# A graph network on one core: rings of four halves for gathered rows, and messages made with the output matrix as weights

### What is the reference?

```python
def gat_layer(feat, src, dst, W, a, gamma, beta):
    msg = feat @ W
    attn_src = msg @ a[:dh]
    attn_dst = msg @ a[dh:]
    scores = leaky_relu(attn_src[src] + attn_dst[dst], 0.2)
    e = exp(scores - scores.max())
    denom = segment_sum(e, dst) + 1e-10
    out = segment_sum(msg[src] * (e / denom[dst])[:, None], dst)
    return (out - out.mean(0)) * rsqrt(out.var(0) + 1e-5) * gamma + beta

x = concatenate([gat_layer(feat, src, dst, W_heads[h], ...) for h in range(8)], -1)   # 8 x 64 columns
x = gat_layer(x, src, dst, W_out, a_out, gamma_o, beta_o)                             # 512 -> 128
x = layernorm(feat + x + feat @ W_res + b_res)
# then two mean-aggregating layers (lin of the neighbours' mean + lin of the node) and a layer norm
```

### What was edited?

The buffers of gathered rows and of indices get four halves in both attention passes (the later passes stay at two). The loops go by trips of four halves, so a range's `lo` and `hi` are rounded outward to whole trips of two blocks. In the message stage the output matrix becomes the weights, and 500 nodes are the moving columns; the product has nodes in its columns, ScalarE adds the bias while copying it, TensorE transposes it, ScalarE copies it out again, and VectorE computes the two attention scores of each row, which before were two further columns of the product.

```diff
+RING = 4
+TRIPS = 2 * SB // RING
+def by_pairs(eng, first, lagged, second):
+    def round_(e, chunks, before):
+        for u in chunks[:1]:
+            first(e, u)
+        for u in before:
+            lagged(e - 2, u)
+        for u in chunks[1:]:
+            first(e, u)
+        for u in chunks:
+            second(e, u)
...
-        rows_all = sb("rows", [EP, 2 * TH * ROW0])
+        rows_all = sb("rows", [EP, RING * TH * ROW0])
-        idx = sb("idx", [EP, 2 * TH], I32)
+        idx = sb("idx", [EP, RING * TH], I32)
...
         def halves(eng, spec, lo, hi, nxt, front, main):
+            slots = spec["slots"]
             front(lo, 0, True)
             with eng.Fori(lo, hi) as b:
-                main(b, 0, lambda: front(b, 1, False))
+                for slot in range(slots - 1):
+                    main(b, slot, lambda: front(b, slot + 1, False))
+                ahead = next_trip(eng, spec, nxt, b)
+                main(b, slots - 1, lambda: front(ahead, 0, False))
...
-            eng.sem_inc(sums_ps, 2 * PAIRS)
+            eng.sem_inc(sums_ps, RING * PAIRS)
...
# lo and hi of the ranges, in trips of four halves: lo halved and rounded down, hi halved and rounded up
+            link(ts(lo, lo, -0.5, 0.5, ALU.add, ALU.mult))
+            link(ts(lh[:, 0:NS], lh[:, 0:NS], 0.5, 0.5, ALU.add, ALU.mult))
...
# message stage, ScalarE
+            def add_bias(e, u):
+                eng.wait_ge(S["mps"], e + (u + 3))
+                eng.wait_ge(S["tps"], e + (u + 1))
+                eng.activation(mT[u], psa[0:D, u, 0:CH], ACT.Identity, bias=bcol[:, 0:1]).then_inc(S["zt"], 1)
             def copy_rows(e, u):
...
+                eng.activation(rowb[:, u, :, 0:D], psa[0:NP_, 2 + u, 0:TC * D].rearrange("p (t n) -> p t n", t=TC),
+                               ACT.Copy).then_inc(S["row"], 1)
+            by_pairs(eng, lambda e, u: None, copy_rows, add_bias)
...
# message stage, TensorE
             def messages(e, u):
                 eng.wait_ge(S["nrm"], e + (u + 3))
+                eng.wait_ge(S["zt"], e + (u + 1))
+                for p in range(HP):
+                    last = eng.matmul(psa[0:D, u, 0:CH], wob[:, p, :], y1[:, u, p, :], start=(p == 0), stop=(p == HP - 1))
+                last.then_inc(S["mps"], 1)
+            def turn_messages(e, u):
+                eng.wait_ge(S["zt"], e + (u + 3))
                 eng.wait_ge(S["row"], e + (u + 1))
                 for t in range(TC):
-                    o = psa[0:NP_, 2 * u + t // 2, (t % 2) * (D + 2):(t % 2 + 1) * (D + 2)]
-                    for p in range(HP):
-                        eng.matmul(o, y1[:, u, p, t * NP_:(t + 1) * NP_], wob[:, p, :], start=(p == 0), stop=False)
-                    last = eng.matmul(o, ones[0:1, 0:NP_], brow[:, :], start=False, stop=True)
+                    last = eng.transpose(psa[0:NP_, 2 + u, t * D:(t + 1) * D], mT[u][:, t * NP_:(t + 1) * NP_], ident[:, :])
+                last.then_inc(S["tps"], 1)
+            by_pairs(eng, spread_again, turn_messages, messages)
...
# message stage, VectorE
+            def row_scores(e, u):
+                own = Links(eng, S["own"], (e + u) * 5)
+                eng.wait_ge(S["row"], e + (u + 3))
+                z = rowb[:, u, :, 0:D]
+                for r in range(2):
+                    last = tt(a_prod[r], z, ao_bc[:, r, :].unsqueeze(1).to_broadcast([NP_, TC, D]), ALU.mult)
...
+                for r in range(2):
+                    last = eng.tensor_reduce(nsc[:, ds((e + u) * TC, TC), r], a_prod[r], axis=AX, op=ALU.add)
...
+                own(ts(rowb[:, u, :, D], nsc[:, ds((e + u) * TC, TC), 0], 1.0, None, ALU.mult))
+                eng.sem_inc(S["scored"], 1)
+            by_pairs(eng, normalise_again, row_scores, lambda e, u: None)
```

More of the change, by code:

```diff
@@ L89, in by_chunk @@
         stage(NC - 1, 0)
+def by_pairs(eng, first, lagged, second):
[8 more added lines that the diff above has]
+            second(e, u)
+    round_(0, (0, 1), ())
+    with eng.Fori(1, NC // 2) as i:
+        round_(i * 2, (0, 1), (0, 1))
+    round_(NC // 2 * 2, range(NC % 2), (0, 1))
+    for u in range(NC % 2):
+        lagged(NC - 1, u)
 def by_four(eng, *stages):
@@ L172, in gnn_kernel @@
         lohi = sb("lohi", [1, 2 * NS + NV], I32)
-        rows_all = sb("rows", [EP, 2 * TH * ROW0])
-        rows = rows_all[:, :].rearrange("p (t k) -> p t k", t=2 * TH)
-        idx = sb("idx", [EP, 2 * TH], I32)
+        rows_all = sb("rows", [EP, RING * TH * ROW0])
+        rows = rows_all[:, :].rearrange("p (t k) -> p t k", t=RING * TH)
+        idx = sb("idx", [EP, RING * TH], I32)
         adw = sb("adw", [WIN, 2, PAIRS, 3 * K0], BF16)
@@ L218, in gnn_kernel @@
         bo = sb("bo", [128, 1])
-        brow = sb("brow", [1, D + 2])
+        bcol = sb("bcol", [D, 1])
         bres = sb("bres", [1, D])
@@ L352, in gnn_kernel @@
         h_src = [rows_all[0:NP_, u * (EP * GP // 2):(u + 1) * (EP * GP // 2)].bitcast(BF16) for u in range(2)]
-        oh_dst1 = sb("oh_dst1", [EP, GT, NP_], BF16)
+        ao_bc = rhs[0:NP_, 0, 0:2, 0:D]
+        a_prod = [rhs[0:NP_, 1, r * TC:(r + 1) * TC, 0:D] for r in range(2)]
+        mT = [stg[:, u, :] for u in range(2)]
+        oh_dst1 = rows_all[:, 2 * TH * ROW0:2 * TH * ROW0 + (GT * NP_ + 1) // 2].bitcast(BF16)[:, 0:GT * NP_].rearrange("p (g n) -> p g n", g=GT)
         oh_dst = [stg[:, :, :].rearrange("p b n -> p (b n)").bitcast(BF16)[:, 0:GT * NP_].rearrange("p (g n) -> p g n", g=GT),
-                  oh_dst1[:, :, :]]
+                  oh_dst1]
         lnst = sb("lnst", [NP_, 2, TC, 6])
@@ L390, in gnn_kernel @@
         bias_ps = sem("bias_ps")
-        bias_sb = sem("bias_sb")
-        idx_in = [sem(f"idx_in{i}") for i in range(2)]
-        rows_in = {p: [sem(f"rows_in_{p}{i}") for i in range(2)] for p in ("g0", "g1", "s0", "s1")}
+        idx_in = [sem(f"idx_in{i}") for i in range(RING)]
+        rows_in = {p: [sem(f"rows_in_{p}{i}") for i in range(n)] for p, n in (("g0", RING), ("g1", RING), ("s0", 2), ("s1", 2))}
         adw_in = [sem(f"adw_in{i}") for i in range(2)]
@@ L464, in node_ranges, with halves, next_trip, tile_at @@
             else:
-                rounds(0, WHOLE, 0, SB)
-        def halves(eng, lo, hi, nxt, front, main):
+                rounds(0, WHOLE, 0, TRIPS)
+        def halves(eng, spec, lo, hi, nxt, front, main):
+            slots = spec["slots"]
             front(lo, 0, True)
             with eng.Fori(lo, hi) as b:
-                main(b, 0, lambda: front(b, 1, False))
[L473 to L476, removed]
+                for slot in range(slots - 1):
+                    main(b, slot, lambda: front(b, slot + 1, False))
+                ahead = next_trip(eng, spec, nxt, b)
+                main(b, slots - 1, lambda: front(ahead, 0, False))
+        def next_trip(eng, spec, reg, b):
+            last = 2 * SB // spec["slots"] - 1
+            eng.reg_mov(reg, b + 1)
+            eng.reg_alu(reg, reg, last, ALU.min)
+            return eng.snap(reg, min_val=0, max_val=last)
+        def tile_at(spec, b, slot):
+            return b * (spec["slots"] * TH) + slot * TH
+        def pair_at(spec, b, slot):
+            return b * (spec["slots"] * PAIRS) + slot * PAIRS
+        def block_of(spec, b, slot):
+            return b * (spec["slots"] // 2) + slot // 2
         MAX_ROUNDS = NS * (SN // WIN + 1) + 3 * (N // WIN + 2)
@@ L488, in value @@
             return eng.snap(reg, min_val=1, max_val=most)
[L490 to L493, removed]
+        G0 = dict(name="g0", slots=RING, table=t_gat0, width=ROW0, heads=H, weighted=True, parts=True, window=win0_d, k=K0, cols=SN, count=True, dens=H)
+        G1 = dict(name="g1", slots=RING, table=t_gat1, width=ROW1, heads=1, weighted=True, parts=False, window=win1_d, k=K1, cols=N, count=True, dens=2, lists=True)
+        S0 = dict(name="s0", slots=2, table=t_sage0, width=D, heads=1, weighted=False, parts=False, cols=N, count=False, rest=True)
+        S1 = dict(name="s1", slots=2, table=t_sage1, width=D, heads=1, weighted=False, parts=False, cols=N, count=False, rest=True)
         def acc_view(spec):
@@ L563, in run @@
                     i = count(eng, ni, MAX_BLOCKS)
-                    for half in range(2):
+                    for slot in range(spec["slots"]):
                         k = eng.snap(nk, min_val=0, max_val=MAX_HALVES)
                         eng.reg_add(nk, nk, 1)
-                        eng.wait_ge(idx_in[half], i * 16)
-                        for j in range(half * TH, half * TH + TH):
+                        eng.wait_ge(idx_in[slot], i * 16)
+                        for j in range(slot * TH, slot * TH + TH):
                             if j % 2 == 0:
@@ L698, in _ @@
             phase_end(eng, 8)
+            eng.reg_add(nk, nk, RING - 2)
             for layer, spec in enumerate((S0, S1)):
@@ L762, in front, with main @@
                         eng.dma_start(adw[:, half, q, 0:3 * k], spec["window"][ds(at + s0, WIN), :]).then_inc(adw_in[half], 16)
```

(85 more changed lines are left out.)

74 lines of the change are left out of this document (37 added, 37 removed).

### What did one profiled run look like?

One profiled execution on the slowest core, in us unless ns is written; L12 is line 12 of the kernel. 1 busy time (PEld: TensorE's weight loads), 2 busy tenths in 40 slices (PEclk: granted clock), 3 DMA queues, 4 the chain that ended last, 5 costly groups with the idle time before them and its releaser, 6 DMA issues.

```text
span 8359.6 us, 199952 instructions
## 1 busy us (share of the span) xinstructions
PE 5831.8 (70%) x51906; PEld 4301.4 (51%) x51907; DVE 4784.2 (57%) x14591; ACT 3043.5 (36%) x7548; POOL 5167.3 (62%) x4758
## 2 busy tenths in 40 slices
PE   3467776767675695666666666565778875688888
PEld 2355655556553464666666666544444443344444
DVE  5455555555555415666666666645666665455555
ACT  0111111111112003555555555520455553466665
POOL 1476767667671005777777777412778885677776
PEclk9765556555655555555555555555899998899999
DMA  3222222222223332222222222212455554444444
GB/s 89 57 55 71 55 70 56 74 51 55 70 55 97 123 92 39 50 50 51 50 51 50 51 50 50 39 41 68 110 123 123 126 124 110 105 118 117 118 117 107
DMA packets 626023, 649.45 MB, mean 78 GB/s; under 512 B 347257, under 2 KB 518870, under 8 KB 625617
## 3 DMA queue, kind: packets, MB, share of 16 engines
q0 software_dynamic: 194624, 386.92, 22.4%
q1 hardware_dynamic: 359708, 238.15, 9.9%
q10 hardware_dynamic: 71640, 23.81, 1.1%
HBM read 564.73 MB, written 83.23 MB: 78 GB/s over the span
## 4 chain that ended last, share of the span: by engine, by line
DVE 25%; PE 19%; DMA 18%; issue 18%; POOL 8%; DVEq 4%; SPq 3%; ACT 3%; ACTq 1%; POOLq 0%
DMA acc<-list_dst 7%; POOL acc L594 7%; PE psa L1295 6%; DMA rows<-t_gat,idx 5%; PE psc L1255 4%; PE psa L1525 2%; DVE acc L1585 2%; POOL rows L573 1%; DVE acc L1637 1%; DMA t_gat<-acc 1%; DVE s_m L1691 1%; DMA acc<-t_part,acc 1%; DVEq L553 1%; DVE s_l L1690 1%; DVE acc L1584 1%
## 5 line engine op out<-in xcount | busy, mean ns | idle before, releaser
L573 POOL DMA_INDIRECT rows<-t_gat,idx x3200 | 3167.0, 990 | 1366.8 <-issue 904.9
L594 POOL DMA_INDIRECT acc<-t_part,acc x1400 | 1829.2, 1307 | 549.1 <-issue 456.3
L1295 PE MATMUL psa<-rhs,rows 128*128 128x176 f32 (+1 forms) x6400 | 1764.7, 439 | 10.6 <-DVEq L1776 1.5
L1122 ACT ACTIVATE acc<-psa 128x384 bf16<-128x384 f32 x3200 | 1290.4, 505 | 885.4 <-PE psa L1369 749.8
L1295 PEld LDWEIGHTS psa<-rhs,rows 128*128 128x128 f32 x6400 | 1547.0, 317 | 116.1 <-DVEq L1776 67.4
L1369 PE MATMUL psa<-den,rhs 125*32 125x384 bf16 x12800 | 784.3, 342 | 202.2 <-ACT acc L1122 154.8
L1283 PE MATMUL psc<-oh,wgt 128*8 128x22 f32 (+1 forms) x6400 | 297.1, 206 | 662.3 <-ACT wgt L1028 659.4
L1028 ACT ACTIVATE wgt<-s_d 128x64 f32<-128x64 f32 (+1 forms) x400 | 94.8, 237 | 1781.0 <-DVE s_d L1692 1781.0
L1023 ACT ACTIVATE oht<-psc 22x1024 bf16<-22x1024 bf16 x406 | 411.7, 1014 | 790.7 <-PE psc L1255 790.7
L1283 PEld LDWEIGHTS psc<-oh,wgt 128*8 128x8 f32 (+1 forms) x6400 | 239.8, 95 | 773.6 <-ACT wgt L1028 769.8
L973 ACT ACTIVATE acc<-stg,acc 128x128 bf16<-128x128 f32 x1818 | 552.8, 387 | 196.5 <-issue 114.4
(11 more groups left out here) (332 smaller groups left out, 8664.8 us busy)
## 6 DMA issues: line engine op xcount, KB each, us to landing
rows<-list_src SPq DMA_DIRECT2D x200, 500.0 KB
rows<-t_gat,idx POOLq DMA_INDIRECT x3200
acc<-y_d SPq DMA_DIRECT2D x50, 1000.0 KB, 5.0
y_d<-stg SPq DMA_DIRECT2D x100, 250.0 KB, 2.0
acc<-t_part,acc POOLq DMA_INDIRECT x1400
acc<-t_sage SPq DMA_DIRECT2D x300, 62.5 KB
adw<-win_d SPq DMA_DIRECT2D x836, 2.2 KB
adw<-win_d SPq DMA_DIRECT2D x788, 0.4 KB
```

The lines of the kernel that those rows point to most:

```text
L573: eng.indirect_dma_start(rows[:, j, 0:spec["width"]], None, spec["table"], bass.IndirectOffsetOnAxis(ap=idx[:, j:j + 1], axis=0)).then_inc ...
L594: eng.indirect_dma_start(h_prow[u][:, t, :], None, t_parts[layer], bass.IndirectOffsetOnAxis(ap=h_idx[u][:, t:t + 1], axis=0)).then_inc(h_ ...
L1122: eng.activation(h_rows[:, g, :], psa[:, g % 4, 0:D3], ACT.Copy).then_inc(hyb["ev"], 1)
L1295: last = eng.matmul(sums(half, q, h), rows[:, half * TH + j, 0:D], right, start=(j == 2 * q), stop=(j == 2 * q + 1))
```

### How fast was the old version?

| what | value |
|---|---|
| median of 3 runs | 8369.56 us |
| profiled execution, own time | 8361.13 us |
| profiled execution, span | 8359.6 us |
| busy share PE / PEld / DVE / ACT / POOL | 70% / 51% / 57% / 36% / 62% |
| mean granted TensorE clock | 0.672 of full |
| chain that ended last | DVE 25%, PE 19%, DMA 18%, issue 18%, POOL 8% |

### Faster or slower?

Run time went down by 2.4%.

The kernel after takes 8166.11 us, the median of 8 runs (8159.51 to 8173.15), against 8369.78 us in 8 runs of the kernel before (8351.53 to 8381.95). The ratio is 0.9758, with a 95% interval of 0.9748 to 0.9769: faster by 2.4%, about 204 us.

A forecast was written before the change was run, and what follows sets the result against it. GpSimd's gathers were taken to pace G0, VectorE's list work to fill G1's time beside the gathers, and TensorE to bound the message stage; 81 - 80 - 5 - 75 - 3 = -82 us gave 8288 us, range 8245 to 8335.

The forecast's parts named there:

- The step that failed: Message stage: with TensorE's clock at its lower level, a chunk takes 10.5 us, not 13.8, so 75 us saved.
- Four transposes: Message stage: at no more than 0.44 us each on TensorE, they add 1.8 us a chunk.
- a longer tail: Message stage: about 7 us taken off the 82 us saved, leaving 75 us.
- The price of a pass: Message stage: 130 columns take 442 ns, so 500 take 1.70 us and a chunk's four products 6.8 us.
- VectorE fits under TensorE: Message stage: VectorE's new score work, some 3 us beside 2.2 us, fits under TensorE's 10.5 us a chunk.
- G0 comes out even: Pass G0: four slots save about 80 us at four borders; rounding adds 8 halves, 81 us.
- G1 gains 5 us: Pass G1: VectorE's list work fills the time beside the gathers, so only 5 us of gain is allowed.
- The sum: Whole kernel: 81 - 80 - 5 - 75 - 3 = -82 us, so 8288 us.
- the direction: Whole kernel: faster, at a chance of 0.91, against 0.04 for same and 0.05 for slower.
- the setup: Before pass G0: it loses a few small operations, 3 us.
- The way in which it could have ended slower: G0's extra halves cost their full 81 us and the message stage keeps 13.8 us a chunk: 8450 us; slower 0.05.

### Why was the prediction wrong in size?

**Main cause of the outcome.** Of the 198 us between the two traces, 130 lie in the message stage, and the main cause of them is that the bias no longer goes through TensorE as a product of one row. In the old stage such a product followed every four full ones, and TensorE's clock stood at 0.50 for the whole stage though the engine was busy 317 of 348 us. With that product alone left out of the old kernel the stage fell from 348.7 to 189.8 us and its clock rose to 0.79. With such a product put into the new stage, whose products had been cut to 125 columns, the stage rose from 226.2 to 348.1 us and the clock fell from 0.82 to 0.51. Either way the stage changed by more than the products' own 0.72 us each, which make 72 us in 25 chunks of four.

**The step that failed.** The prediction took from the trace that the clock in the message stage is at its lower level, and priced the new stage there: 10.5 us a chunk in place of 13.8, so 75 us saved. The stage saved 130 us. The clock is not a property of the stage but depends on the instructions in it, and the change took away those that held it down: the new stage ran at 0.81.

How much of the 55 us that the forecast missed is the clock can only be estimated. With the one-row products put into the new stage, at a clock of 0.51, a pair of chunks takes 27.6 us (2850.58 to 2878.22 us in the timeline of that run), and its eight tiles hold 8 x 2.71 = 21.7 us of them. Sixteen passes of 500 columns in their place, at the 0.83 us that one takes at the lower clock (weight loads at 2856.83, 2857.66 and 2858.49 us in the trace after), are 13.3 us. So the new stage would take about 19.3 us a pair at the lower clock, or about 243 us. It was measured at 218 us: the clock is worth about 25 us, and the work saved is about 105 us, not 75. With the 72 us that the one-row products held themselves, their absence then accounts for about 97 of the 130 us. A second group of terms was therefore too small by about 30 us. Four transposes were put at 1.8 us a chunk and take 1.0 us (eight in 2.07 us), which is 19 us in 25 chunks, and 7 us were taken off for a longer tail, which grew by 3 us (from the last normalisation to the stage's end, 13.7 us before and 16.5 us after).

The clock's worth differs with the form of the stage. With the products cut to 125 columns the one-row products hold 8 x 0.72 = 5.8 us of the 27.6 us, and without them a pair takes 17.4 us in the same stretch: 4.5 us a pair, about 56 us in all, are then the clock. The swap of the operands is not what brought the gain: with its long passes cut to 125 columns the new stage was only 8 us longer, and the old layout without the bias product, at 189.8 us, was shorter than either.

The Trainium skill, in "TensorE: Matmul & The Clock Gate", section "Part 1: The HAM clock gate (the "warmup" mystery)", says that the lower clock is the default and that activity releases it. The trace agrees where TensorE stands still (from 2740 to 2752 us of the trace after it does nothing, and its clock is 0.50). But busy time as the profile counts it does not foretell the level: at 334 busy us of 349 the clock was 0.51, at 165 of 227 it was 0.82.

**The price of a pass.** The forecast took 442 ns as the cost of a product of 130 columns. The rows are passes, two to a float32 product, and 442 ns is longer than the time from one pass to the next (eight in 2.1 us). Scaled up it gave 1.70 us for 500 columns, and two passes at the lower clock do take 2 x 0.83 us: two errors that met, so that this term was right by luck. The forecast counted 32 records and sixteen products a chunk, which would have shown that a record is half a product.

**VectorE fits under TensorE.** Only nearly. The forecast put 3 us of new score work a chunk beside TensorE's longer time. Its size was right, but in the new stage the second normalisation of a pair of chunks stands behind the scores of two chunks, 6.2 us, and TensorE waits 2.14 us for it in the timeline. With both normalisations put ahead of the scores, the stage fell from 218.4 to 201.5 us.

**G0 comes out even.** The forecast set 80 us less idle time of GpSimd at the ends of ranges against 81 us for eight more halves. G0 gained 32 us. The two terms that were named held: the idle time at the four borders came to 77 us less (37 us each, now 18 us), and a first wait of 11.6 us that was not forecast is gone as well. That makes 89 us. The rounding cost 78 us when it was made alone on the buffer of two. What was missing is the pace between borders. From 766.0 to 1179.2 us the kernel before gathers 40 halves, 10.33 us each; after, from 746.1 to 1154.2 us, 10.20 us each. With two halves a gather still had to wait now and then for a place: the trace before has 14 waits of 0.4 to 3 us between the borders, 26 us in all beyond the usual 0.3 us, and the trace after has none. The 10.1 us read off two neighbouring halves did not show them. As a check on the sum, G0 with the same rounded ranges took 2385.8 us with two halves and 2278.7 us with four, without the new message stage: the deeper buffer is worth 107 us there, 8 us less than these parts add up to.

**G1 gains 5 us.** It gained 24 us, 30 us with the rings alone. This is more than the spread: G1 took 2203 to 2211 us in the five traces with four halves and 2233 to 2243 us in the three with two. VectorE's list work does set its pace, as the forecast said, but the loop's end lay on that path. The timeline of VectorE after, the first instruction of each half:

```profile
4052.35 0.17 DVE L1740 TENSOR_SCALAR pen<-psc 128x8 f32<-128x8 f32 x1 [0.84 <-DVE acc L1664]
4062.70 0.17 DVE L1740 TENSOR_SCALAR pen<-psc 128x8 f32<-128x8 f32 x1 [0.39 <-DVE acc L1625]
4073.79 0.17 DVE L1740 TENSOR_SCALAR pen<-psc 128x8 f32<-128x8 f32 x1 [0.39 <-DVE acc L1664]
4084.30 0.17 DVE L1740 TENSOR_SCALAR pen<-psc 128x8 f32<-128x8 f32 x1 [0.51 <-DVE acc L1625]
4096.02 0.17 DVE L1740 TENSOR_SCALAR pen<-psc 128x8 f32<-128x8 f32 x1 [0.84 <-DVE acc L1664]
```

The same of the kernel before:

```profile
4208.76 0.17 DVE L1688 TENSOR_SCALAR pen<-psc 128x8 f32<-128x8 f32 x1 [0.81 <-DVE acc L1614]
4219.10 0.17 DVE L1688 TENSOR_SCALAR pen<-psc 128x8 f32<-128x8 f32 x1 [0.51 <-DVE acc L1575]
4230.80 0.17 DVE L1688 TENSOR_SCALAR pen<-psc 128x8 f32<-128x8 f32 x1 [0.81 <-DVE acc L1614]
4241.15 0.17 DVE L1688 TENSOR_SCALAR pen<-psc 128x8 f32<-128x8 f32 x1 [0.51 <-DVE acc L1575]
4252.85 0.17 DVE L1688 TENSOR_SCALAR pen<-psc 128x8 f32<-128x8 f32 x1 [0.81 <-DVE acc L1614]
```

Two blocks take 43.7 us after and 44.1 us before. The gap of 0.8 us comes at the end of every block before, and at every other one after, where the gap between is 0.39 us. The difference of 0.42 us at half of 98 blocks is 21 us of the 24. That the loop's end makes the gap is argued from its place; no run took it away by itself.

**The sum, the direction and the setup.** Between the two traces the forecast fell short by 116 us: 55 in the message stage, 33 in G0, 19 in G1, 2 in the setup, and 6 in the stages that it left out. Faster was right, by both parts. The setup was forecast 3 us shorter and is 5 us shorter. The way in which it could have ended slower did not come: GpSimd fetched four halves ahead of a border's store in place of two, and a chunk of the message stage took 8.7 us, not its old 13.8.

### What carries over to other kernels?

Before a stage is priced at the clock that its rows show, ask which of its instructions the change takes away. In this kernel a thin product between full ones (a bias as a product of one row) held TensorE at half clock while the profile called it busy. Leaving out a hundred such products saved 159 us, though they held only 72 us themselves. The old form without that product was the shortest of all message stages measured (189.8 us), though it still lacks the bias, so a bias folded in elsewhere would be the first thing to try; that was not run. A deeper ring does not speed up the engine that fills it, but it does remove its pauses at borders and now and then between them; set against that what the coarser loop adds in rounded work, here 107 us gained against 78 us.

### What did the runs show of the hardware that was not expected?

With one float32 product of a single row after every four of 128 rows, the granted clock was 0.50 to 0.51 on average over 349 us in three kernels, with two different layouts of the operands (nodes as weights, and the output matrix as weights). Without it, it was 0.79 to 0.84 on average in five kernels. With it the clock stayed at 0.50 through 25 us of work without a break; without it the clock rose inside a run of full products. At that clock a product of one row and 125 columns takes longer than one of 128 rows: 0.72 us of the 2.71 us of a tile, from its start to the start of the next, against 0.50 us for each of the four full ones. Whether it is the single row itself or the time that it takes from the full ones that keeps the clock low was not tried.
